# Attention and int4 projection on eight cores: the kernel maximum spread by TensorE, GpSimd's output steps reordered, first tiles turned in two banks

**Trace summary.** The page is one execution under the profiler, slowest core; times in us unless marked ns, Lnnn a source line. Parts: engine busy times, 40 slices in busy tenths (PEclk is TensorE's granted clock), DMA queues, the critical chain, the costliest instruction groups (busy, mean ns, idle before and its releaser), DMA issues.

```text
span 530.5 us, 8462 instructions; the slowest of 8 cores (524.2 to 530.5 us)
## 1 busy us (share of the span) xinstructions
PE 482.7 (91%) x2721; PEld 245.4 (46%) x2768; DVE 206.3 (39%) x422; ACT 182.5 (34%) x385; POOL 115.8 (22%) x107
## 2 busy tenths in 40 slices
PE   5887989963999977899999999999999999999994
PEld 1334855531444443454455555455444455444442
DVE  4019977713877543665232232201033132413201
ACT  4013676611532022233234535323223354332120
POOL 5402311204995023423102002020102000010200
PEclk9999999995999989999999999999999999999999
DMA  7996799611001553555011002021102000100200
GB/s 92 152 199 209 275 313 215 188 2 5 1 2 58 155 175 130 200 195 180 20 41 41 1 0 82 1 79 42 39 0 82 0 2 1 74 7 1 81 40 40
DMA packets 15033, 45.33 MB, mean 85 GB/s; under 512 B 1632, under 2 KB 5856, under 8 KB 14224
## 3 DMA queue, kind: packets, MB, share of 16 engines
q0 software_dynamic: 9520, 23.27, 18.4%
q1 hardware_dynamic: 5472, 21.53, 12.4%
HBM read 42.83 MB, written 8.39 MB: 97 GB/s over the span
## 4 chain that ended last, share of the span: by engine, by line
PE 63%; DMA 16%; POOL 8%; issue 7%; DVE 3%; ACT 2%; POOLq 0%; DVEq 0%; ACTq 0%; SPq 0%
PE bank L411 18%; PE bank L379 17%; PE bank L366 8%; PE bank L436 7%; PE bank L428 6%; DMA xr<-xown 4%; DMA xs<-xall 3%; PE bank L294 3%; DMA out<-xr 3%; DMA xn<-wq 2%; PE bank L397 2%; DMA pxt<-scr_h 2%; POOL xn L712 2%; POOL xn L706 2%; PE bank L341 2%
## 5 line engine op out<-in xcount | busy, mean ns | idle before, releaser
L379 PE MATMUL bank<-xnT,qT 128*128 128x512 bf16 (+1 forms) x514 | 118.5, 374 | 14.0 <-ACT pr L491 12.3
L411 PE MATMUL bank<-xn,ptb 128*128 128x512 bf16 x530 | 125.7, 379 | 2.0 <-ACT ptb L504 1.3
L565 DVE TENSOR_REDUCE negm<-bank 128x1 f32<-128x512 f32 (+1 forms) x72 | 47.2, 660 | 141.8 <-PE bank L379 114.2
L379 PEld LDWEIGHTS bank<-xnT,qT 128*128 128x128 bf16 x528 | 50.9, 99 | 66.9 <-issue 16.5
L411 PEld LDWEIGHTS bank<-xn,ptb 128*128 128x128 bf16 x544 | 51.4, 98 | 54.8 <-issue 1.2
L504 ACT CAST ptb<-bank 128x512 bf16<-128x512 f32 (+1 forms) x72 | 40.5, 562 | 100.6 <-PE bank L397 100.4
L491 ACT ACTIVATE pr<-bank,negm 128x512 bf16<-128x512 f32 (+1 forms) x72 | 47.9, 666 | 78.2 <-DVE negm L565 77.9
L428 PE MATMUL bank<-weff,xnT 128*128 128x512 bf16 x247 | 59.9, 383 | 7.8 <-DVE xr L608 7.3
L366 PE MATMUL bank<-xnT,m_sb 128*128 128x512 bf16 (+1 forms) x320 | 58.0, 336 | 1.5 <-ACT xnT L473 1.5
L719 POOL DMA_DIRECT2D out<-xr x16 | 9.2, 577 | 212.9 <-DVE xr L608 212.9
L662 POOL TENSOR_TENSOR xr<-xr,biasb_s 128x1024 f32<-128x1024 f32 x16 | 39.4, 2464 | 51.8 <-DMA xr<-xown 51.8
(11 more groups left out here) (64 smaller groups left out, 367.5 us busy)
## 6 DMA issues: line engine op xcount, KB each, us to landing
xs<-xall SPq DMA_DIRECT2D x22, 512.0 KB, 5.9
xr<-xown POOLq DMA_DIRECT2D x16, 512.0 KB, 3.9
out<-xr POOLq DMA_DIRECT2D x16, 512.0 KB, 2.9
xnT<-xall SPq DMA_DIRECT2D x10, 512.0 KB, 8.2
xn<-wker SPq DMA_DIRECT2D x4, 1024.0 KB, 12.1
xn<-wq POOLq DMA_DIRECT2D x8, 256.0 KB, 13.0
xn<-wk POOLq DMA_DIRECT2D x8, 256.0 KB, 12.0
wv_sb<-wvT POOLq DMA_DIRECT2D x2, 1024.0 KB, 17.5
```

The lines of the kernel that those rows point to most:

```text
L379: mm = t.matmul(ps_s[n % 2][:, 0:w], q_of(p)[:, cc * 512 + (p % 4) * 128:cc * 512 + (p % 4 + 1) * 128], tokens_T[:, b, cc, 0:w], start=(cc ...
L411: mm = t.matmul(ps_px[h][:, :], ptb[n % 2][:, k * 128:(k + 1) * 128], xn[:, L * C + h * 512:L * C + (h + 1) * 512], start=(L == 0), stop=( ...
L565: v.reduce_max(negm[p % 2][:, b:b + 1], ps_s[n % 2][:, 0:w], axis=AX.X, negate=True).then_inc(v_mx, 1)
```

**Starting point.**

- time, median of 3 (lowest to highest): 533.34 us (531.67 to 535.76)
- the profiled execution's own time: 533.21 us
- its span on the slowest core (all cores): 530.5 us (524.2 to 530.5)
- PE, DVE, ACT, POOL busy: 482.7, 206.3, 182.5, 115.8 us
- chain that ended last, by engine: PE 63%, DMA 16%, POOL 8%, issue 7%, DVE 3%, ACT 2%

**Task.**

```
xn = layernorm(x)                                   # x: 4 x 4096 x 1024 f32
q, k, v = xn Wq', xn Wk', xn Wv'                    # 1024 x 1024 each
attn = softmax(causal(q k' / 32)) v
s = max|kernel| / 7                                 # one number over 1024 x 1024
w = clip(round(kernel / s), -8, 7) * s
out = x + attn + xn w + bias + (xn a) b             # rank 16
```

**Patch.** The round trip through memory goes: DVE splits each partition's maximum into three bf16 parts, multiplies the identity by each, and TensorE multiplies a tile of ones by the three diagonals (`gm0`), so that each partition gets all 128 maxima. POOL now stores tile f, adds the bias to tile f+1, and then loads tile f+2; before, it stored f, loaded f+2 and added the bias to f+2. The last tile is stored in two halves by SP. Odd ones of the first eight turns use the bank of the probabilities. Wv's load is issued after POOL's tile 11, not 9. In the lists, the first 16 turns, the `sc` steps and the context of the eighth tile move (`s7.3` and `x6.3` now stand ahead of `f0.0`), and near the end `t15.0` stands ahead of `w14.1` and `pt15` ahead of `f15.1`.

```diff
+TWO_BANKS = 8
...
 TENSOR_ORDER (parts)
-... s4.0 s4.1 t3.1 x3.0 s4.2 x3.1 s5.0 s5.1 pt3 t4.0 s5.2 ...
+... t3.0 s4.0 pt2 s4.1 t3.1 s4.2 x3.0 x3.1 gm0 s5.0 s5.1 pt3 t4.0 s5.2 ...
-... s7.0 s7.1 pt5 s7.2 t6.0 t6.1 x6.0 t6.2 x6.1 t6.3 x6.2 f0.0 w0.0
+... s7.0 s7.1 pt5 t6.0 t6.1 x6.0 s7.2 t6.2 x6.1 s7.3 t6.3 x6.2 x6.3 f0.0 w0.0
-... f14.1 w14.1 t15.0 t15.1 x15.0 ... x15.7 f15.0 f15.1 pt15 w15.0 w15.1
+... f14.1 t15.0 w14.1 t15.1 x15.0 ... x15.7 f15.0 pt15 f15.1 w15.0 w15.1
...
 VECTOR_ORDER (part)
-... sc1 al2 sc2 dg2 sc3 sc4 lt2 ... sc5 pt2 nm14 sc6 st8.0 sc7 st8.1 gs0 mx4.0 mx4.1 ga0 mx4.2 al4
+... sc2 pt0 al2 sc3 ... nm14 sc4 st8.0 sc5 st8.1 sc6 mx4.0 pt2 sc7 mx4.1 gs0 mx4.2 al4 ga0
...
+    ones = pxt_last[:, 0:128]
+    gdiag = [pxt_last[:, (i + 1) * 128:(i + 2) * 128] for i in range(3)]
+    ps_turn = [bank[2].bitcast(BF16) if n % 2 and n < TWO_BANKS else ps_x for n in range(NT)]
...
+            elif kind == "gm":
+                turn_bank()
+                for k in range(3):
+                    t.wait_ge(v_gd, k + 1)
+                    mm = t.matmul(bank[3][:, 0:128], ones, gdiag[k], start=(k == 0), stop=(k == 2))
+                mm.then_inc(t_gm, 1)
+                turn_free = (v_ga, 1)
...
             elif kind == "gs":
+                v.wait_ge(t_ab, NCH)
+                v.memset(ones, 1.0)
                 v.wait_ge(v_sc, NCH)
-                v.reduce_max(gcol[:, 8:9], gcol[:, 0:8], axis=AX.X).then_inc(v_gm, 1)
+                v.reduce_max(gcol[:, 8:9], gcol[:, 0:8], axis=AX.X).then_inc(v_gp, 1)
+                for k in range(2):
+                    v.wait_ge(v_gp, 2 * k + 1)
+                    v.tensor_copy(out=ghalf[:, k:k + 1],
+                                  in_=gcol[:, 8 + k:9 + k]).then_inc(v_gp, 1)
+                    v.wait_ge(v_gp, 2 * k + 2)
+                    v.tensor_tensor(out=gcol[:, 9 + k:10 + k], in0=gcol[:, 8 + k:9 + k],
+                                    in1=ghalf[:, k:k + 1], op=ALU.subtract).then_inc(v_gp, 1)
+                    v.tensor_scalar(out=gdiag[k], in0=identb[:, :], scalar1=ghalf[:, k:k + 1],
+                                    scalar2=None, op0=ALU.mult).then_inc(v_gd, 1)
+                v.wait_ge(v_gp, 5)
+                v.tensor_scalar(out=gdiag[2], in0=identb[:, :], scalar1=gcol[:, 10:11],
+                                scalar2=None, op0=ALU.mult).then_inc(v_gd, 1)
             elif kind == "ga":
-                v.wait_ge(d_gr, 16)
-                v.reduce_max(gall[:, :], grow, axis=AX.X).then_inc(v_ga, 1)
+                v.wait_ge(t_gm, 1)
+                v.reduce_max(gall[:, :], bank[3][:, 0:128], axis=AX.X).then_inc(v_ga, 1)
...
+        f = NQ - 1
+        for h in range(2):
+            half = slice(h * 512, (h + 1) * 512)
+            y.wait_ge(v_o[h], NQ)
+            y.dma_start(out=out_h[f * 128:(f + 1) * 128, half],
+                        in_=xr[f % 2][:, half]).then_inc(d_last, 16)
+        y.wait_ge(d_last, 32)
...
-            if n == 9:
+            if n == 11:
                 g.wait_ge(d_ker[3], 16)
...
-        g.wait_ge(v_gm, 1)
-        g.dma_start(out=scr_h[:, :], in_=gcol[:, 8:9]).then_inc(d_gc, 16)
-        g.wait_ge(d_gc, 16)
-        g.dma_start(out=grow, in_=scr_h.rearrange("p o -> o p").broadcast_to(
-            [128, 128])).then_inc(d_gr, 16)
...
         add_bias(0)
-        add_bias(1)
         for f in range(NQ):
-            for h in range(2):
-                g.wait_ge(v_o[h], f + 1)
-            g.dma_start(out=out_h[f * 128:(f + 1) * 128, :],
-                        in_=xr[f % 2][:, :]).then_inc(d_out[f % 2], 16)
+            if f + 1 < NQ:
+                for h in range(2):
+                    g.wait_ge(v_o[h], f + 1)
+                g.dma_start(out=out_h[f * 128:(f + 1) * 128, :],
+                            in_=xr[f % 2][:, :]).then_inc(d_out[f % 2], 16)
+                add_bias(f + 1)
             if f + 2 < NQ:
                 rest_in(f + 2)
-                add_bias(f + 2)
```

More of the change, by code:

```diff
@@ L75 @@
 TENSOR_ORDER = """
[L76 to L84, removed]
+ab0 ab1 ab2 ab3 ab4 ab5 ab6 ab7 m0 m1 m2 mz0 mz1 mz2 mz3 xt0 xt1 q0 q1 q2 xt2 xt3 q3 q4 q5 q6 q7 q8
+xt4 q9 q10 xt5 q11 q12 xt6 q13 q14 xt7 xt8 q15 s0.0 s1.0 xt9 s2.0 xt10 s2.1 t0.0 xt11 x0.0 t1.0 q16
+pt0 q17 x1.0 s3.0 t2.0 pt1 s3.1 t2.1 x2.0 x2.1 q18 q19 xt12 q20 xt13 q21 q22 xt14 q23 xt15 t3.0 s4.0
+pt2 s4.1 t3.1 s4.2 x3.0 x3.1 gm0 s5.0 s5.1 pt3 t4.0 s5.2 t4.1 x4.0 s6.0 t4.2 x4.1 x4.2 t5.0 s6.1 pt4
+t5.1 x5.0 s6.2 t5.2 x5.1 s6.3 x5.2 s7.0 s7.1 pt5 t6.0 t6.1 x6.0 s7.2 t6.2 x6.1 s7.3 t6.3 x6.2 x6.3
+f0.0 w0.0 f0.1 w0.1 f1.0 w1.0 f1.1 w1.1 f2.0 w2.0 f2.1 w2.1 xt16 f3.0 xt17 w3.0 xt18 f3.1 xt19 w3.1
+xt20 f4.0 xt21 w4.0 pt6 f4.1 w4.1 f5.0 w5.0 f5.1 w5.1 t7.0 xt22 f6.0 t7.1 x7.0 t7.2 x7.1 t7.3 x7.2
+x7.3 w6.0 xt23 f6.1 pt7 w6.1 q24 xt24 q25 q26 q27 q28 q29 q30 q31 f7.0 s8.0 s8.1 w7.0 s8.2 s8.3 f7.1
+s8.4 s9.0 s9.1 w7.1 t8.0 f8.0 t8.1 s9.2 x8.0 t8.2 s9.3 x8.1 t8.3 s9.4 x8.2 t8.4 x8.3 x8.4 s10.0 t9.0
 pt8 s10.1 t9.1 s10.2 x9.0 xt25 t9.2 s10.3 x9.1 t9.3 s10.4 x9.2 t9.4 x9.3 s10.5 x9.4 w8.0 xt26 f8.1
@@ L93 @@
 x14.0 t14.2 s15.3 x14.1 t14.3 s15.4 x14.2 t14.4 x14.3 s15.5 t14.5 x14.4 s15.6 t14.6 s15.7 x14.5
-t14.7 x14.6 x14.7 f13.0 w13.0 pt14 f13.1 w13.1 f14.0 w14.0 f14.1 w14.1 t15.0 t15.1 x15.0 t15.2 x15.1
-t15.3 x15.2 t15.4 x15.3 t15.5 x15.4 t15.6 x15.5 t15.7 x15.6 x15.7 f15.0 f15.1 pt15 w15.0 w15.1
+t14.7 x14.6 x14.7 f13.0 w13.0 pt14 f13.1 w13.1 f14.0 w14.0 f14.1 t15.0 w14.1 t15.1 x15.0 t15.2 x15.1
+t15.3 x15.2 t15.4 x15.3 t15.5 x15.4 t15.6 x15.5 t15.7 x15.6 x15.7 f15.0 pt15 f15.1 w15.0 w15.1
 """
@@ L99 @@
 ab0 ab1 ab2 ab3 ab4 ab5 ab6 ab7 mo0.0 mo0.2 mo1.4 mo1.6 mo2.0 mo2.2 mo3.6 ln0 mo3.4 xt0 xt1 ln1 q0
[L100 to L105, removed]
+q1 q2 xt2 xt3 q3 q4 ln2 q5 q6 ln3 q7 q8 xt4 q9 q10 xt5 q11 ln4 q12 xt6 q13 q14 xt7 xt8 q15 ln5 e0.0
+xt9 al0 e1.0 xt10 al1 t0.0 xt11 px0 t1.0 e2.0 q16 al2 e2.1 q17 px1 t2.0 e3.0 t2.1 ln6 e3.1 px2 al3
+q18 q19 xt12 ln7 q20 xt13 q21 q22 xt14 q23 xt15 t3.0 ln8 e4.0 t3.1 e4.1 e4.2 px3 al4 e5.0 t4.0 e5.1
+t4.1 e5.2 al5 t4.2 px4 t5.0 e6.0 t5.1 e6.1 t5.2 e6.2 e6.3 al6 px5 t6.0 e7.0 t6.1 e7.1 t6.2 e7.2 t6.3
+e7.3 al7 px6 ln9 ln10 xt16 xt17 xt18 xt19 ln11 xt20 xt21 ln12 t7.0 xt22 t7.1 ln13 t7.2 t7.3 px7 xt23
+ln14 q24 q25 q26 ln15 q27 q28 q29 q30 q31 e8.0 e8.1 e8.2 e8.3 e8.4 al8 e9.0 t8.0 e9.1 t8.1 xt24 e9.2
 t8.2 e9.3 t8.3 e9.4 al9 t8.4 px8 t9.0 e10.0 t9.1 e10.1 e10.2 xt25 t9.2 e10.3 t9.3 e10.4 t9.4 e10.5
@@ L116 @@
 ab0 ab1 ab2 ab3 ab4 ab5 ab6 ab7 mo0.1 mo0.3 mo1.5 mo1.7 st0.0 mo2.1 mo2.3 st0.1 mo3.7 st1.0 nm0
[L117 to L130, removed]
+mo3.5 st1.1 st2.0 nm2 st2.1 st3.0 st3.1 nm4 st4.0 nm6 st4.1 st5.0 nm8 st5.1 sc0 mx0.0 nm10 al0 mx1.0
@@ new lines @@
+sc1 dg0 al1 lt0 dg1 lt1 mx2.0 mx2.1 sc2 pt0 al2 sc3 dg2 lt2 st6.0 mx3.0 pt1 st6.1 mx3.1 st7.0 al3
+nm12 st7.1 dg3 lt3 nm14 sc4 st8.0 sc5 st8.1 sc6 mx4.0 pt2 sc7 mx4.1 gs0 mx4.2 al4 ga0 mx5.0 dg4 lt4
+pt3 mx5.1 mx5.2 qd0 al5 dg5 qd1 lt5 mx6.0 qd2 pt4 mx6.1 mx6.2 qd3 mx6.3 al6 qd4 dg6 lt6 mx7.0 qd5
+pt5 mx7.1 qd6 mx7.2 mx7.3 qd7 al7 nm16 dg7 nm17 lt7 w0.0 st9.0 st9.1 w0.1 nm18 w1.0 nm19 w1.1 st10.0
+st10.1 w2.0 nm20 nm21 w2.1 st11.0 w3.0 st11.1 w3.1 nm22 nm23 w4.0 pt6 st12.0 st12.1 w4.1 nm24 nm25
@@ new lines @@
+w5.0 st13.0 w5.1 st13.1 nm26 nm27 st14.0 st14.1 w6.0 nm28 pt7 nm29 w6.1 st15.0 st15.1 nm30 nm31
+mx8.0 mx8.1 w7.0 mx8.2 mx8.3 mx8.4 al8 dg8 lt8 mx9.0 mx9.1 w7.1 mx9.2 mx9.3 mx9.4 al9 dg9 lt9 mx10.0
+pt8 mx10.1 mx10.2 mx10.3 mx10.4 mx10.5 al10 dg10 w8.0 lt10 pt9 w8.1 mx11.0 mx11.1 mx11.2 mx11.3
+mx11.4 mx11.5 al11 dg11 lt11 w9.0 pt10 w9.1 w10.0 pt11 w10.1 mx12.0 mx12.1 w11.0 mx12.2 mx12.3
+mx12.4 mx12.5 w11.1 mx12.6 al12 dg12 lt12 mx13.0 mx13.1 mx13.2 mx13.3 mx13.4 mx13.5 mx13.6 al13 dg13
+lt13 mx14.0 mx14.1 pt12 mx14.2 mx14.3 mx14.4 mx14.5 mx14.6 mx14.7 al14 dg14 lt14 w12.0 w12.1 pt13
@@ L131 @@
+mx15.0 mx15.1 mx15.2 mx15.3 mx15.4 mx15.5 mx15.6 mx15.7 al15 dg15 lt15 w13.0 pt14 w13.1 w14.0 w14.1
+pt15 w15.0 w15.1
 """
@@ L154, in build_nc @@
         d[nm] = nc.dram_tensor(nm, shp, dt, kind="ExternalInput").ap()
-    scr_h = nc.dram_tensor("scr_h", [128, 1], F32, kind="Internal").ap()
     out_h = nc.dram_tensor("out", [NQ * 128, C], F32, kind="ExternalOutput").ap()
@@ L193, in build_nc @@
     epsc = sb("epsc", [128, 1], F32)
-    gcol = sb("gcol", [128, 9], F32)
+    gcol = sb("gcol", [128, 16], F32)
+    ghalf = sb("ghalf", [128, 2], BF16)
     gall = sb("gall", [128, 1], F32)
@@ L209, in build_nc @@
     pxt_early = xnT[:, 6 * 4096:8 * 4096]
-    grow = pxt_last.bitcast(F32)[:, 0:128]
+    ones = pxt_last[:, 0:128]
+    gdiag = [pxt_last[:, (i + 1) * 128:(i + 2) * 128] for i in range(3)]
     aTs, bms = pxn[0:16, :], pxt_last[0:16, :]
@@ L247, in build_nc @@
     t_ab, t_m, t_x, t_q, t_s = sem("t_ab"), sem("t_m"), sem("t_x"), sem("t_q"), sem("t_s")
+    t_gm = sem("t_gm")
     t_p, t_c, t_pt, t_w = sem("t_p"), sem("t_c"), sem("t_pt"), [sem("t_w0"), sem("t_w1")]
@@ L256, in build_nc @@
     v_o = [sem("v_o0"), sem("v_o1")]
-    v_ng = sem("v_ng")
```

(41 more changed lines are left out.)

**Effect.** Run time went down by 3.7%.

The changed kernel takes 514.17 us (511.58 to 517.35), against 534.0 us before: a ratio of 0.963, with a 95% interval of 0.959 to 0.967. The profiled execution took 513.96 us, with spans of 503.6 to 512.4 us on the eight cores.

A forecast was written before the change was run, and what follows sets the result against it. TensorE was taken to bound the kernel, busy nearly throughout from about 220 us, so only gaps before that and at the end could shrink. The sum was 533.3 - 16 - 4 - 2 = 511 us, range 503 to 520.

The forecast's parts named there:

- nearly all of the maximum's way counts: Before `f0`: rounding starts some 16 us earlier, and TensorE's about 42 us of work against 45 us lets nearly all count.
- The size of the new way: From maximum to `ga`: small DVE steps, three short products and a reduction take about 5 us, replacing 21.8 us.
- the two banks of the first turns: Before 80 us: they spare up to 2 us, but the kernel weights' loads bound what follows, so none was counted.
- 4 us from GpSimd's output steps: Output tiles: `f` waits 7.3 us for DVE's additions; adding the next tile's bias while the store lands saves 4 us.
- 2 us at the end: Kernel's end: the new order hides the last turn and half of the last store goes earlier, saving 2 us.
- the likeliest case: Whole kernel: 511 us predicted, 503 to 520; faster by over 1% was given 0.94.

**Why the prediction came out as it did.**

- **The sum.** 511 us was forecast (503 to 520) and 514.17 measured, 3.7% off the time before. The main cause is the kernel maximum's way to all partitions: with that way alone put back through memory, the changed kernel took 531.05 us, 0.991 of the kernel before instead of 0.963, and the first product with the quantised weights started at 167.8 us instead of 150.5 (medians of the cores). That part is worth 2.7 of the 3.7%, about 15 us. With the new way alone in the kernel before, the time was 524.16 us, 0.977 of that kernel, or 12.2 us less.

- **That nearly all of the maximum's way counts.** The prediction took about 16 us off the start of rounding and let all of it count, since TensorE had about 42 us of work for the 45 us from the maximum to the first product with the quantised weights. That was right: the reduction of the 128 maxima starts 13.4 us earlier (median of the cores, 111.3 instead of 124.7 us), and this product starts 13.7 us earlier (150.5 instead of 164.2), although 2.7 us more work (3.5 in the prediction) stands ahead of it. In every profile it starts 0.2 to 0.6 us after the last addition to the weights has ended, and that addition starts 35.6 to 38.4 us after the reduction. But there was nothing to spare: in the changed kernel TensorE is busy for 41.4 of the 42.8 us from the maximum to this product and waits 0.2 us or less in front of it. The last rounded piece is even ready 1.5 us before its addition starts, because DVE first waits for the last scores of the eighth tile, which now stand ahead of this product. So TensorE's own list, and no longer rounding, sets this point, by a small margin. With the new way alone in the kernel before, where those scores stand behind it, TensorE still waited some 1.5 us for the weights on every core.

- **Which wait it was.** The trace of before names 12.3 us of TensorE behind the softmax, because DVE, whose list is in order, stood at the row from memory and not at the scores' maxima. That wait was not the cause by itself. With the way through memory put back and DVE's reduction moved behind the next scores, TensorE was no longer held there; it waited 16.2 us for the quantised weights instead, and the kernel took 532.52 us. With the way through memory, the chain maximum, row, rounding, weights sets the time, and the wait only shows where the engine runs dry.

- **The size of the new way.** It was taken as 5 us and takes 3.6 to 3.9 on all cores. The maximum itself comes 3.9 us later, at 107.7 instead of 103.8 us (median), so the reduction gains 13.4 us and not the 17 that the way saves (20.4 to 3.6 us, medians). With the new way alone in the old lists the maximum came at 103.9 us, so the delay comes with the rest of the change. The prediction counted nothing for the two banks of the first turns, and in the whole change the maximum came no earlier; neither the banks nor the moved steps were tried alone. Since TensorE's list now sets the first product with the quantised weights, an earlier maximum alone need not bring that product forward; no run tried it.

- **4 us from GpSimd's output steps: the size failed.** The reasoning was that the products of an output tile wait 7.3 us for additions that the store, load and bias hold up, and that a shorter wait shortens the stretch. The trace of the kernel before bears the mechanism out: on its slowest core the chain that ended last (what the profile finds by going back from the last instruction to what released each step) goes through these steps from 177 to 224 us. The rows are start, duration and what:

```profile
213.91 2.92 DMA out<-xr
...
217.50 4.26 DMA xr<-xown
...
221.90 2.35 POOL xr L662
...
225.19 1.89 PE bank L428 x8
```

  The 4 us did not come. With GpSimd's old steps put back in the changed kernel, the wait was 7.8 instead of 4.6 us (slowest cores), but the stretch from the first product with the quantised weights to the ninth tile's scores was 88.3 instead of 87.0 us (medians), and the kernel stood at 0.963 of the one before, as with the new steps. That is 1.3 us, which these runs can't tell from nothing; what the steps alone would give in the kernel before was not run. The prediction took the shorter wait for the gain and left out what stands close behind it: once the output steps are shorter, the chain that ended last goes through the 16 late token tiles instead. They pass two buffers in pairs, and each pair waits for the normalisation of the one before. The changed kernel:

```profile
188.62 6.50 DMA xs<-xall
...
202.96 4.25 DMA xs<-xall
...
212.12 5.49 DMA xs<-xall
...
223.80 6.67 DMA xs<-xall
...
232.91 0.59 ACT qT L507
233.50 0.14 issue
233.64 7.03 PE bank L385 x24
```

  From 188.6 to 223.8 us that is three pairs, 11.7 us each. From the end of the last addition to the weights until the last tile is normalised it takes 83.2 us before, 81.4 us changed, and 82.5 us changed with the old output steps (medians). Behind the first product with the quantised weights, the chain passes the loads of later pairs on all eight cores of the changed kernel, on none of the kernel before, and on four with the old steps put back: the two paths are almost equally long. That this loop sets the pace in the changed kernel is read from the chain and from these lengths; no run changed the loop.

- **2 us at the end: about right.** From the last context product to the end it is 11.3 us instead of 13.9. In the slowest cores' traces, 1.1 us of it comes from the last context's turn, which now lies between the two halves of the last tile's products with the quantised weights (5.1 us from the start of those products to that of the last ones, with Wv, now 4.0), and 1.3 us from the last store in two halves by SP (9.2 us from the start of the products with Wv to the end, now 7.9); the halves and SP were not tried apart. Another 1.4 us, not forecast, came earlier, between the ninth tile's first scores and the last context product: a wait of 0.9 us for a probability copy near the end has gone, and a tile's turn of 0.45 us moved ahead of that stretch.

- **Why the time is 3 us above the likeliest case.** The four stretches, in order, give 13.7, 1.9, 1.4 and 2.6 us, 19.6 in all. The forecast had 16 for the first, 4 for the second and 2 at the end, 22 in all: the first stretch, with its later maximum and TensorE's full list, and the output steps fell short by 4.4 us together, and the middle and the end gave 2.0 more. So the sum is as close as it is partly by luck.

**What to carry to other kernels.**

When one number must reach all partitions, trace the chain from it to the first product that needs it and compare its end with the work that TensorE has until then; that difference is the price, and the place of the longest wait need not be. Once that work fills the stretch, a still shorter chain gives nothing more. A step put into another engine's in-order list costs what it waits for its turn: the same three products answered in 3.6 us where their place and their input met, and in 10.6 where they did not. A shorter wait shortens a stretch only if the chain that ends last goes through it, and only until the next chain ends last: ask how far behind that one is.

**What the runs showed of the hardware.**

- The round trip of 128 numbers took 16.5 to 20.3 us in two transfers on the eight cores of the kernel before, with little else moving on the slowest core (3 GB/s from 104 to 126 us, at a share of 0.16 of the DMA engines). The split differs by core (store 7.7 to 15.1 us, row 3.5 to 12.2 us), the sum less: 8.1 and 12.2 us on core 2, 14.3 and 4.6 us on core 3. What decides the split stays open. The Trainium skill's page "DMA: Bandwidth & Descriptors", section "Anatomy of one DMA — SWDGE (gpsimd) path", fits a transfer by 2.0 us and bytes over 436 GB/s; by that page I estimate 2.0 us for the 0.5 KB store and 2.2 us for the 64 KB row. Against the sum of these two, 4.2 us, the traces show four to five times as much, and the measurement decides.
- Right behind waits of 16 to 17 us eight products of 512 columns took 3.57 and 3.62 us, and 1.89 us otherwise. The granted clock was 0.50, the lower of its two levels (1.2 of 2.4 GHz), in the 4 us behind the wait of 17.0 us (130 to 134 us), and 1.00 again from 137 to 145 us, after TensorE had been busy throughout; in the changed kernel, where there is no such wait, it was 1.00 from 100 to 160 us.
